# A causal attention and expert kernel: the last block's steps reordered, and idle products on TensorE before the expert stage

**Profile.** The page is one execution under the profiler, slowest core; times in us unless marked ns, Lnnn a source line. Parts: engine busy times, 40 slices in busy tenths (PEclk is TensorE's granted clock), DMA queues, the critical chain, the costliest instruction groups (busy, mean ns, idle before and its releaser), DMA issues.

```text
span 307.4 us, 7376 instructions
## 1 busy us (share of the span) xinstructions
PE 275.1 (89%) x2784; PEld 230.1 (75%) x2784; DVE 231.0 (75%) x575; ACT 228.8 (74%) x429; POOL 106.2 (35%) x140
## 2 busy tenths in 40 slices
PE   7889899999999999999999999989788159999970
PEld 7658677878878778878787878868576159999960
DVE  1789976775778999777899877788866614798880
ACT  4499787788797788889778888896735317888860
POOL 6033211322132433434334242453252500555462
PEclk9999999999999999999999999999999758999995
DMA  6869999990000000000000000000010163566500
GB/s 185 230 185 346 299 248 266 260 217 0 2 3 0 2 0 3 11 20 9 2 0 2 2 20 9 11 0 2 3 35 2 35 193 130 195 201 214 184 29 1
DMA packets 31718, 27.35 MB, mean 89 GB/s; under 512 B 1771, under 2 KB 25270, under 8 KB 31684
## 3 DMA queue, kind: packets, MB, share of 16 engines
q1 hardware_dynamic: 29828, 24.48, 29.8%
q0 software_dynamic: 1248, 2.14, 2.2%
q10 hardware_dynamic: 608, 0.28, 0.4%
HBM read 9.46 MB, written 11.78 MB: 69 GB/s over the span
## 4 chain that ended last, share of the span: by engine, by line
PE 71%; DVE 13%; ACT 7%; issue 4%; POOL 2%; DMA 1%; POOLq 0%; DVEq 0%; ACTq 0%
PE ps_work L996 8%; PE ps_scores L1246 7%; PE ps_scores L1050 7%; PE ps_work L997 6%; PE ps_work L998 6%; PE ps_scores L1044 5%; PE ps_work L991 4%; PE ps_ctx L1079 4%; PE ps_ctx L1081 3%; PE ps_ctx L1080 3%; PE ps_scores L1257 3%; PE ps_proj L1257 3%; DVE p_lo L675 2%; PE ps_work L1032 2%; PE ps_proj L996 2%
## 5 line engine op out<-in xcount | busy, mean ns | idle before, releaser
L416 POOL TENSOR_SCALAR_AFFINE_SELECT probs<-probs 128x512 f32<-128x512 f32 x64 | 47.4, 762 | 132.3 <-ACT probs L493 132.2
L493 ACT ACTIVATE probs<-ps_scores,log_factor 128x1024 f32<-128x1024 f32 x64 | 54.2, 900 | 15.6 <-PE ps_scores L1044 15.4
L675 DVE TENSOR_TENSOR p_lo<-probs,p_hi 128x1024 f16<-128x1024 f32 x64 | 58.7, 959 | 3.5 <-ACT p_hi L500 3.4
L500 ACT CAST p_hi<-probs 128x1024 f16<-128x1024 f32 x64 | 50.2, 837 | 0.2 <-POOL probs L416 0.2
L1050 PE MATMUL ps_scores<-w2T 64*128 64x256 f32 x256 | 50.2, 389 | 0.0
L1044 PEld LDWEIGHTS ps_scores<-w2T 64*128 64x128 f32 x256 | 35.5, 186 | 13.1 <-issue 11.6
L1079 PEld LDWEIGHTS ps_ctx<-v_hi,p_hi 128*128 128x128 f16 x384 | 34.7, 98 | 12.3 <-issue 7.9
L478 ACT ACTIVATE w2T<-ps_work,small 128x512 f32<-128x512 f32 x64 | 40.8, 694 | 2.5 <-PE ps_work L998 2.4
L1044 PE MATMUL ps_scores<-w2T 64*128 64x128 f32 x256 | 42.0, 284 | 0.0
L1079 PE MATMUL ps_ctx<-v_hi,p_hi 128*128 128x65 f16 x384 | 38.4, 195 | 3.2 <-DVE p_lo L675 1.7
L596 ACT ACTIVATE w2n<-ps_scores,w1n 128x128 f32<-128x128 f32 x92 | 26.3, 369 | 17.0 <-PE ps_scores L1246 16.9
(11 more groups left out here) (183 smaller groups left out, 642.6 us busy)
## 6 DMA issues: line engine op xcount, KB each, us to landing
slots<-fill SPq DMA_DIRECT2D x4, 2244.0 KB, 22.5
w1n<-wb SPq DMA_DIRECT2D x23, 259.0 KB
w2n<-in_L_ffn_w_dram SPq DMA_DIRECT2D x1, 2048.0 KB, 15.1
w2n<-slots SPq DMA_DIRECT2D x19, 66.0 KB, 2.3
x_all<-in_L_attn_states_dram SPq DMA_DIRECT2D x1, 768.0 KB, 8.3
wb<-in_L_attn_Wq_dram SPq DMA_DIRECT2D x2, 256.0 KB, 3.9
wb<-in_L_attn_Wk_dram SPq DMA_DIRECT2D x2, 256.0 KB, 4.2
wb<-in_L_attn_Wv_dram SPq DMA_DIRECT2D x2, 256.0 KB, 4.3
```

The lines of the kernel that those rows point to most:

```text
L416: pool.affine_select(out=v, in_=v, compare_op=ALU.is_ge, fill=0.0, base=0, pattern=[[0, 4], [1, P]], channel_multiplier=-1).then_inc(probs ...
L493: act.activation(probs[:, g % 2, cols], ps[:, cols], ACT.Exp, scale=DH ** -0.5, bias=log_factor[:]).then_inc(exp_done, 1)
L500: act.copy(p_hi[:, g % 2, cols], probs[:, g % 2, cols]).then_inc(p_hi_ready, 1)
L675: dve.tensor_tensor(p_lo[:, g % 2, cols], probs[:, g % 2, cols], p_hi[:, g % 2, cols], ALU.subtract).then_inc(probs_ready, 1)
```

**Timings so far.**

| What | us |
|---|---|
| time before, median of 3 runs | 307.81 (307.74 to 307.96) |
| time of the profiled execution | 310.56 |
| its span | 307.4 |
| TensorE busy | 275.1 (89%) |
| VectorE busy | 231.0 (75%) |
| ScalarE busy | 228.8 (74%) |
| GpSimd busy | 106.2 (35%) |

**Computes.**

```python
# x: 8 sequences of 256 tokens, 128 features; 16 heads of 64; 8 experts, inner width 512
q, k, v = (tanh(x @ W + b) for W, b in ((Wq, bq), (Wk, bk), (Wv, bv)))
alpha = softmax(where(causal, q @ k.T / sqrt(64), lowest))          # per sequence and head
x = layernorm(x + tanh((alpha @ v) @ Wo + bo))

aff = x @ centroids.T                                               # 8 numbers for each token
e = argmax(aff); gate = sigmoid(aff[e])
h = relu(layernorm(x, ln_g[e], ln_b[e]) @ w1[e].T + b1[e])
y = x + h @ w2[e].T + b2[e]                                         # only the token's own expert
out = layernorm(x + gate * y + (1 - gate) * x)
```

**Modification.** In the tail, the variance (`stats_of`, `moments`) comes ahead of taking the affinities and choosing. The third block's `place` and `place_slots` move from group 30 to behind the last group's `normalise`. The transposed sum of x, `yT`, gets two buffers, and from the second block on its sum is made in group 1 of the block and not in group 6. TensorE runs twelve products of the identity with itself, whose result nobody reads, once GpSimd has issued the third of the last block's four scatters.

```diff
+KEEP_WARM_ROWS = 12
...
-        yT = sb("yT", [P, BLOCK])
+        yT = sb("yT", [P, 2, BLOCK])
...
-                wait(pool, aff_taken, b)
+                wait(pool, aff_taken, b - 1)
                 pool.wait_ge(xT_split, 2 * (b + 1))
-                pool.tensor_tensor(yT[:], ...
+                pool.tensor_tensor(yT[:, b % 2, :], ...
...
-                if i == 6:
+                if i == (6 if s == 0 else 1):
                     sum_xT(s)
...
             root(BLOCKS - 1)
             for t in range(BLOCK_TILES):
                 scatter(BLOCKS - 1, t)
+                if t == 2:
+                    pool.nop().then_inc(scatter_begun, 1)
...
-                if s >= 1 and i == (6 if s == BLOCKS - 1 else 7):
+                if 1 <= s < BLOCKS - 1 and i == 7:
                     place(s - 1)
                     place_slots(s - 1)
             low_ctx(GROUPS - 2)
             normalise(GROUPS - 1)
+            place(BLOCKS - 2)
+            place_slots(BLOCKS - 2)
             low_ctx(GROUPS - 1)
...
             last_residual()
+            link(stats_of(range(BLOCK_TILES)))
+            moments()
             take_aff(BLOCKS - 1)
             choose(BLOCKS - 1)
-            link(stats_of(range(BLOCK_TILES)))
-            moments()
             take_ranks(BLOCKS - 1)
...
             for n in range(9, 16):
                 turn_weights(n)
+            pe.wait_ge(scatter_begun, 1)
+            for n in range(KEEP_WARM_ROWS):
+                pe.matmul(ps_ctx[:, 0, 0:P], ident[:], ident[:], start=True, stop=True)
```

More of the change, by code:

```diff
@@ L424, in sum_xT @@
             def sum_xT(b):
-                wait(pool, aff_taken, b)
+                wait(pool, aff_taken, b - 1)
                 pool.wait_ge(xT_split, 2 * (b + 1))
-                pool.tensor_tensor(yT[:], xT_hi[:, b % 2, :].bitcast(F32), xT_lo[:, b % 2, :].bitcast(F32),
+                pool.tensor_tensor(yT[:, b % 2, :], xT_hi[:, b % 2, :].bitcast(F32), xT_lo[:, b % 2, :].bitcast(F32),
                                    ALU.add).then_inc(xsum_ready, 1)
@@ L434, in add_attn @@
                 pool.wait_ge(proj_drained, b + 1)
-                pool.tensor_tensor(yT[:], yT[:], aT[:], ALU.add).then_inc(yT_ready, 1)
+                pool.tensor_tensor(yT[:, b % 2, :], yT[:, b % 2, :], aT[:], ALU.add).then_inc(yT_ready, 1)
             def scatter(b, t):
@@ L886, in _ @@
             dve.wait_ge(proj_drained, BLOCKS)
-            dve.tensor_tensor(yT[:], yT[:], aT[:], ALU.add).then_inc(yT_ready, 1)
+            dve.tensor_tensor(yT[:, (BLOCKS - 1) % 2, :], yT[:, (BLOCKS - 1) % 2, :], aT[:], ALU.add).then_inc(yT_ready, 1)
             last_residual()
+            link(stats_of(range(BLOCK_TILES)))
+            moments()
             take_aff(BLOCKS - 1)
             choose(BLOCKS - 1)
-            link(stats_of(range(BLOCK_TILES)))
-            moments()
             take_ranks(BLOCKS - 1)
@@ L1125, in write_beside @@
                     pe.wait_ge(yT_ready, blk + 1)
-                    return affinities(beside_aff)
+                    return affinities(blk, beside_aff)
                 pe.wait_ge(chosen_ready, blk + 1)
@@ L1129, in write_beside, with affinities @@
                 return ranks(beside_rank)
-            def affinities(o):
+            def affinities(blk, o):
                 for t in range(BLOCK_TILES):
-                    last = pe.matmul(o[:, t * E:(t + 1) * E], yT[:, t * P:(t + 1) * P], cenT[:], start=True, stop=True)
+                    last = pe.matmul(o[:, t * E:(t + 1) * E], yT[:, blk % 2, t * P:(t + 1) * P], cenT[:], start=True, stop=True)
                 return last
@@ L1156, in last_affinities @@
                 b = fill_work("aff", blk)
-                affinities(ps_work[:, b, 0:BLOCK_TILES * E]).then_inc(work_filled[b], 1)
+                affinities(blk, ps_work[:, b, 0:BLOCK_TILES * E]).then_inc(work_filled[b], 1)
             def last_ranks(blk):
```

**After the run.** Faster: a run takes 0.69% less time than it did.

The changed kernel took 306.30 us (median of 5 executions, 305.14 to 306.43) where the kernel before, beside it, took 307.96 us (307.74 to 308.89). The ratio is 0.9931, 95% interval 0.9914 to 0.9948: faster by some 2 us (1.7 us between the medians), outside the range that was forecast.

What follows compares the result with a forecast made beforehand. Between last group and expert stage, one chain was taken to bind (variance, GpSimd's power, payload, four scatters, row load), with TensorE setting the pace behind it; 1.4 + 0.3 + 2.3 - 0.2 = 3.8 us gave 304.0 us, range 302.7 to 305.7.

Steps and rivals of the forecast that it cites:

- The warm clock: Expert stage's start: twelve idle products from near 242.4 avoid some 5 us at half speed, worth 2.3 us, less 0.2 us.
- The order of the tail: Tail: variance first, from about 232.4, has GpSimd's power done near 236.1 beside choice, ranks and slots; gains about 1.4 us.
- The slots' place: Third block's slots moved off VectorE: at most 0.7 us won, about 0.4 us paid back delaying the last low part; 0.3 us.
- The path to the other side: Third block's scatters, some 6 us later, delay last slots; idle products overrun the landing, clock no sooner: 308.6 us; slower 0.03.

**Why the prediction was wrong.**

The forecast was 304.0 us, within 302.7 to 305.7; measured were 306.3 us. The main cause of the measured gain is that GpSimd's sum of x no longer lies beside VectorE's choice of experts, whose last operation took 0.98 us beside it and takes 0.19 us now. GpSimd's power, which now runs beside the choice in the tail, comes second. The twelve idle products, forecast as the largest term, add nothing that shows in the median: without them the kernel took 305.94 us, 0.9914 of before (0.9892 to 0.9937), with them 306.3 us, 0.9931. Without products and with the sum put back it took 307.45 us, without products and with the old order of the tail 306.73 us. So, of the 2.4 us (308.36 to 305.94) that the kernel without products gains, the sum is worth 0.9 us by the traces and up to 1.5 us by the times, clear of the noise, and the order some 0.8 us, which the times alone don't set apart from noise. The slots' new place is worth 0.6 us by the traces. That the gain is 1.7 us and not the 3.8 us forecast has as its main cause that the clock's 2.3 us didn't come.

- **The warm clock, forecast at 2.3 us less 0.2 us: this is the step that failed**, in three places.
  - *When the products run.* The forecast had them begin near 242.4, behind the third scatter, at the half clock, and end as the rows land. GpSimd's signal passed ahead of scatters that were still queued: the trace has it at 238.57, the second scatter at 238.92 and the third at 240.20. The products ran 238.64 to 241.58 at the full clock, and TensorE then had 4.6 us without work until the rows had landed.
  - *Whether the clock holds.* Over 11 executions three had a mean clock of 0.985 or 0.986 and took 305.1 to 305.4 us. Eight were at 0.970 to 0.977 and took 306.2 to 306.6 us. Two of the three were profiled: the clock fell near 246.4 and was back near 249.8 in both. What it did in the eight isn't in a trace. The same products in the kernel before ran while the clock was at half, brought it back near 244.2, and it fell again near 247.6, ahead of the rows; the kernel took 0.9986 of before (0.9971 to 1.0002).
  - *What a full clock is worth.* With 30 products, which reach to 246.0, the clock was full through the first tiles and the time 304.97 us, in every execution within 0.2 us: 1.0 us better than with none, not 2.3 us. Two things make it less. The forecast halved TensorE's time over some 5 us as if TensorE alone were the pace there. But the fill of the expert stage (its first tiles) has a chain over ScalarE: three stretches of rectifications of 1.0 to 1.15 us and a table load of 1.28 us, which a full TensorE clock doesn't shorten. From TensorE's first work on the rows to its first product behind that load it is 9.7 us at the full clock and 11.2 us with the clock at half for the first 5 us: 1.5 us. And the products hold the rows up by more than the 0.2 us forecast: with 30 of them TensorE's read of the table of experts, which stands behind them in its program, ended at 247.2, and the first turn of the rows, landed at 246.5, came 0.7 us late. The same read had ended at 242.9 with twelve. No run has the read ahead of the products, so what a full clock gives without that delay (by these numbers an estimated 1.7 us) is not measured.

  On the clock the page "TensorE: Matmul & The Clock Gate" of the Trainium skill (section "What's actually happening") says that the count of slow products at a start differs between executions of one kernel. No run here counts them; what the executions of the changed kernel show is that the mean clock differs, 0.970 in one and 0.986 in another.

- **The order of the tail, forecast at 1.4 us: right in its mechanism, too large in size.** The variance ahead of the choice does take GpSimd's power of 1.67 us off the chain, and the ranks and slots then end last. The payload was ready 1.1 us nearer in the first profiled execution. In the executions profiled without products and with 30 the first scatter came only 0.55 and 0.8 us nearer to the last norm, since the order opened a new wait. TensorE has nothing from about 232.3 to 234.1, and in these executions its clock then fell to half until 238. The 28 turns of weights took 4.92 us and not 3.58 us, and the gate's exponential, queued on ScalarE behind two copies of turned weights, came 0.55 us later without products.

- **The slots' place, forecast at 0.3 us, 0.7 won and 0.4 paid back.** The traces show 0.59 us won (5.82 us from group 30's norm to the next before, 5.23 us after, and the same 5.23 us with the sum put back). Nothing was paid back: from the last norm to its low part it was 2.31 us before and 2.30 us after, as the slots, from 225.4 to 226.8, fit into VectorE's wait for ScalarE. It wasn't timed alone.

- **The sum of x, forecast at nothing: an omission.** The sum of the forecast has no term for it and gives no reason for leaving it out. But in group 30 before, an operation of 128 x 32 numbers took 0.98 us beside the sum of 1.27 us and ended with it, where 0.19 us is its time. The last block's norm won 0.8 us and the blocks before 0.3 us, 1.1 us in all; with the sum put back, 0.86 us of them were lost again. So part of the measured gain came by a mechanism that the forecast didn't have.

- **The base.** The forecast's sums were worked on a profile with a span of 307.4 us. Twelve later executions of the same kernel had 305.6 to 307.1 us, so this trace was a long one, and part of what it promised wasn't there to win in the median. The 4.4 us between the two first profiles, close to the forecast 3.8 us, come from a long execution of before and the shortest of after: that closeness is luck.

- **The path to the other side** (the third block's scatters, issued later, hold up the last slots) didn't occur: the last of them ran at 231.27 and the last slots were made at 235.2 with no wait for them.

**What to carry to other kernels.**

Let idle products reach close to the work that needs the clock: here those that ended 4.6 us ahead of it added nothing in the median, those that ended 0.5 us ahead of the landing kept it full. Place them by the time at which their signal fires in the trace, not by the line where the signal stands behind queued transfers, and look at what stands behind them in the engine's program: a read of a table queued there cost 0.7 us. Price a warmer clock by the chain that it shortens: 5 us of it at half cost 1.5 us and not 2.5 us, because ScalarE set half of that chain. Look at each small operation on the chain for one that lasts much longer than its like; a large GpSimd operation beside it may be moved, here for as much as the cleverer order or more. Two more are left in the changed kernel: the two operations ahead of the last of the choice take 0.57 and 0.55 us beside GpSimd's masking of the attention (213.18 to 214.40), and 0.19 us each in the tail. Moving that masking wasn't tried.

**What the runs showed of the hardware.**

- **GpSimd and VectorE.** A VectorE operation with both inputs in on-chip memory waited out a GpSimd operation on 128 x 512 numbers: 0.98 us, from 215.00 to 215.98, beside a sum that ran 214.67 to 215.94, and 0.19 us with the sum elsewhere. With the sum put back alone it took 0.98 us again. A reduction with one input, begun at 214.78 in the same stretch, took its usual 0.19 us. The page "SBUF — State Buffer" of the Trainium skill (section "Who interferes with whom") states this: a VectorE instruction with two SBUF inputs contends with a GpSimd instruction that reads SBUF, and a `tensor_reduce` doesn't. By that rule the trace agrees in both, 0.98 us and 0.19 us.
- **A signal on GpSimd runs ahead of queued scatters.** It fired at 238.57, as the first of four scatters ended (237.58 to 238.62), and the third was still to run at 240.20. In the kernel before with the products added, they began at 240.69, again after the first scatter alone (239.63 to 240.67).
- **The clock falls after idle times of very different length.** TensorE had been idle for about 1.7 us before (240.35 to 242.1) and for 4.8 us after (241.58 to 246.4) when it fell from the level of 2.4 GHz to that of 1.2 GHz. A gap of under 2 us in the tail was followed by the half clock in three profiled executions with the new order (without products, with 30, and with the sum put back), and not in two others, both of the changed kernel. Back-to-back products brought it back: 6.8 us after work returned in the first trace, and 3.5 us after they began in the kernel before with products.
- **Executions of one kernel differ ahead of the change as well**: the first norm came at 23.92 us in one trace of before and at 24.59 us in another.
